# Second tile's energies in two other PSUM banks, earlier statistics and keys, in a fused cross-attention and mixture-of-experts kernel

### What does this kernel compute?

```python
x = x + xattn(layernorm(x), ctx)              # x (16, 64, 512), ctx (16, 64, 128)
x = x + ffn(layernorm(x))

# xattn: batch of 16 maps of 64 channels; Wq, Wk, Wv, Wskip are 64 x 64
energy = einsum('bcn,bcm->bnm', Wq @ up, Wk @ down) / 8
attention = softmax(energy, axis=-1)
result = Wskip @ up + einsum('bnm,bcm->bcn', attention, Wv @ down)

# ffn: 8 experts of 512 x 512, the two best of each token
logits = x @ W_gate + b_gate
_, top_idx = top_k(logits, 2)
y_all = relu(einsum('bsd,edh->bseh', x, W_e) + b_e)
y = take_along_axis(y_all, top_idx[..., None], axis=2).mean(axis=2)
```

### Which lines change?

The energies of tile 1 go to the banks `gate_bank` and `acc` instead of the two halves of `energy`, so they no longer wait for the exponentials of tile 0. `skip(0)`, which writes `acc`, waits for the exponentials of tile 1 and moves behind the transposes of tile 0. On TensorE the order becomes energies(1), keys and values of group 1, `gate_sum`, energies(2), transposes of tile 0, `skip(0)`, values(0). VectorE takes the statistics of tile 3, the row maxima of tile 1, the copy of the keys of group 1 and the norm of tile 2 (which ScalarE did before) ahead of the division of tile 0. Of the two high parts of weights that ScalarE made ahead of the exponentials of tile 1, one is made behind the last copy of `turned`, and the other later. The loads keep their order.

```diff
-        HI_START, HI_ROUTE, HI_GATHER, HI_EACH = 2, 12, 9, 2
+        HI_ROUTE, HI_GATHER, HI_EACH = 12, 9, 2
...
+        def energy_of(t, j):
+
+            return (gate_bank, acc)[j][:] if t == 1 else energy[:, j, :]
...
             root1(2)
+            root1(3)
...
             exps(0, lambda: kv_copy(0, slice(2, 4)))
-            norm1(2)
-            split_hi(HI_START)
             exps(1)
...
                 if t == NT - 1:
+                    split_hi(1)
                     parts_copy(NT - 3)
...
             norm1(1)
-            stats1(2)
-            mean_var1(2)
+            for t in (2, 3):
+                stats1(t)
+                mean_var1(t)
             v.wait_ge(consts, N_CONST)
             v.tensor_reduce(pick[:], ...).then_inc(pick_done, 1)
+            row_max(1, 0)
+            row_max(1, 1)
+            kv_copy(1)
+            norm1(2)
             normalise(0)
...
-                if after:
+                if before and after:
                     row_max(t + 1, 0)
                     row_max(t + 1, 1)
-                if t == 0:
-                    kv_copy(1)
...
                 if after:
                     normalise(t + 1)
+                if t == 0:
+                    stats1(4)
+                    mean_var1(4)
...
             def energies(t):
                 pe.wait_ge(xn_done, t + 1)
                 pe.wait_ge(kv_sb, t // 2 + 2 if t >= 2 else 1)
-                if t >= 1:
+                if t == 2:
+                    pe.wait_ge(exp_done, PAIR)
+                elif t >= 3:
                     pe.wait_ge(exp_done, PAIR * t)
...
             def skip(t):
                 if t == NT - 1:
                     pe.wait_ge(exp_done, PAIR * NT)
-                elif t >= 1:
+                elif t == 0:
+                    pe.wait_ge(exp_done, PAIR * 2)
+                else:
                     pe.wait_ge(acc_used, t)
...
             energies(1)
             keys_values(1)
+            gate_sum()
+            energies(2)
+            turn_probs(0)
             skip(0)
-            turn_probs(0)
-            gate_sum()
             for t in range(NT - 2):
-                energies(t + 2)
+                if t:
+                    energies(t + 2)
                 values(t)
```

More of the change, by code:

```diff
@@ L422, in root1 @@
                 pool.tensor_tensor(rstd[:, t, :], mv[:, t, 1:2], power[:], ALU.pow).then_inc(rstd_done, 1)
-                if t >= 2:
+                if t >= 3:
                     pool.wait_ge(rstd_done, t + 1)
@@ L451, in _ @@
                     root2(t - 1)
-                for i in range(3 if t == 0 else t + 4, min(t + 5, NT)):
-                    root1(i)
+                if t + 4 < NT:
+                    root1(t + 4)
                 if t >= 1 and t - 1 not in ACT_NORM2:
@@ L531, in exps @@
                         q = j * NCH + c
-                        ins = act.activation(probs[:, t % 2, c, j, :], energy[:, j, c * M:(c + 1) * M], ACT.Exp,
+                        ins = act.activation(probs[:, t % 2, c, j, :], energy_of(t, j)[:, c * M:(c + 1) * M], ACT.Exp,
                                              bias=negmax[:, t % 2, q:q + 1], accum_out=rowsum[:, t % 2, q:q + 1])
@@ L565, in norm1 @@
             def norm1(t):
-                act.wait_ge(shift_done, t - 1)
+                act.wait_ge(shift_done, t - 2)
                 if t >= NXN:
@@ L665, in row_max @@
                 v.tensor_reduce(negmax[:, t % 2, NCH * j:NCH * (j + 1)],
-                                energy[:, j, :].rearrange("p (q m) -> p q m", m=M), AX.X, ALU.max,
+                                energy_of(t, j).rearrange("p (q m) -> p q m", m=M), AX.X, ALU.max,
                                 negate=True).then_inc(negmax_done, 1)
@@ L792, in _ @@
                     mean_var2(t - 1)
-                for i in range(3 if t == 0 else t + 4, min(t + 5, NT)):
-                    stats1(i)
-                    mean_var1(i)
+                if before and t + 4 < NT:
+                    stats1(t + 4)
+                    mean_var1(t + 4)
                 if t == 1:
@@ L970, in energies @@
                         r = slice(j * C, (j + 1) * C)
-                        mm = pe.matmul(energy[:, j, c * M:(c + 1) * M], xn[r, t % NXN, c * P:(c + 1) * P],
+                        mm = pe.matmul(energy_of(t, j)[:, c * M:(c + 1) * M], xn[r, t % NXN, c * P:(c + 1) * P],
                                        kv[r, t // 2, t % 2, :], start=True, stop=True)
```

### Where does the old version spend its time?

How to read it: one execution, slowest core, us unless ns; L and a number is a source line. 1 busy time by engine, 2 the same in 40 slices (tenths; PEclk the granted TensorE clock), 3 DMA queues, 4 the chain that set the end, 5 groups by cost and what they waited for, 6 DMA issues and landing times.

```text
span 148.5 us, 2992 instructions
## 1 busy us (share of the span) xinstructions
PE 130.7 (88%) x812; PEld 88.5 (60%) x812; DVE 104.9 (71%) x241; ACT 86.9 (59%) x253; POOL 85.8 (58%) x111
## 2 busy tenths in 40 slices
PE   6875999999999987796869999999999999999800
PEld 2344754654555443442348888888888888888600
DVE  0486998998899878699875997788887754533300
ACT  1369989998997945799924775444333334333110
POOL 7422339676678604000678588788788786445550
PEclk9999999999999999999999999999999999999995
DMA  3799999999033300796557558498889589636641
GB/s 77 256 369 343 390 387 385 388 387 362 29 141 146 143 0 0 265 265 262 191 159 248 171 82 154 122 150 150 162 147 172 140 146 135 80 35 97 87 66 17
DMA packets 14643, 27.11 MB, mean 183 GB/s; under 512 B 2848, under 2 KB 3872, under 8 KB 14496
## 3 DMA queue, kind: packets, MB, share of 16 engines
q0 software_dynamic: 4480, 9.44, 34.4%
q1 hardware_dynamic: 9504, 16.77, 31.4%
q10 hardware_dynamic: 640, 0.67, 1.6%
HBM read 18.49 MB, written 9.44 MB: 188 GB/s over the span
## 4 chain that ended last, share of the span: by engine, by line
PE 74%; ACT 10%; DMA 6%; issue 3%; DVE 2%; ACTq 1%; POOL 1%; POOLq 0%; DVEq 0%
PE energy L1117 37%; PE turned L1107 6%; PE energy L971 5%; PE turned L992 5%; PE bank L983 5%; PE bank L1000 5%; ACT w_hi L562 4%; DMA res<-in_x_dram 4%; PE bank L1017 3%; DMA xg<-normed_rows,gather_i 2%; ACT probs L532 2%; PE bank L1030 1%; PE bank L956 1%; PE bank L948 1%; ACT hi_token L608 1%
## 5 line engine op out<-in xcount | busy, mean ns | idle before, releaser
L481 POOL DMA_INDIRECT out_dram<-ysb,scatter_i x20 | 31.7, 1583 | 14.9 <-ACT ysb L623 11.9
L616 ACT CAST xgT_hi<-turned 128x512 fp32r<-128x512 f32 x20 | 11.7, 587 | 34.7 <-PE turned L1107 34.7
L465 POOL DMA_INDIRECT xg<-normed_rows,gather_i x20 | 20.7, 1034 | 17.5 <-DVE gather_i L866 11.7
L890 DVE TENSOR_TENSOR ysb<-energy,b_rep 128x512 f32<-128x512 f32 x20 | 13.8, 691 | 18.3 <-PE energy L1117 18.3
L532 ACT ACTIVATE probs<-energy,negmax 128x128 f32<-128x128 f32 x64 | 22.5, 378 | 4.9 <-DVE negmax L665 4.9
L1117 PE MATMUL energy<-w_hi,xgT_hi 128*128 x80 | 23.4, 414 | 0.4 <-ACT xgT_hi L616 0.4
L755 DVE TENSOR_TENSOR w_lo<-w_raw,w_hi 128x512 fp32r<-128x512 f32 x32 | 21.6, 682 | 0.7 <-issue 0.7
L1117 PE MATMUL energy<-w_hi,xgT_lo 128*128 x80 | 21.9, 395 | 0.0
L1117 PE MATMUL energy<-w_lo,xgT_hi 128*128 x80 | 21.5, 391 | 0.0
L562 ACT CAST w_hi<-w_raw 128x512 fp32r<-128x512 f32 x32 | 17.4, 618 | 0.0
L1117 PEld LDWEIGHTS energy<-w_hi,xgT_lo 128*128 128x128 f32 x80 | 15.0, 188 | 3.5
(11 more groups left out here) (139 smaller groups left out, 189.7 us busy)
## 6 DMA issues: line engine op xcount, KB each, us to landing
w_raw<-in_L_ffn_W_e_dram SPq DMA_DIRECT2D x8, 1024.0 KB, 12.6
out_dram<-res SPq DMA_DIRECT2D x8, 256.0 KB, 4.7
normed_rows<-xn SPq DMA_DIRECT2D x8, 256.0 KB, 2.1
b_rep<-in_L_ffn_b_e_dram SPq DMA_DIRECT2D x1, 1536.0 KB, 7.0
res<-in_x_dram SPq DMA_DIRECT2D x1, 1024.0 KB, 10.9
res<-in_x_dram ACTq DMA_DIRECT2D x2, 256.0 KB, 4.2
res<-in_x_dram SPq DMA_DIRECT2D x1, 512.0 KB, 5.9
b_rep<-in_L_ffn_b_e_dram SPq DMA_DIRECT2D x1, 512.0 KB, 4.1
```

Of the source, the lines that this page charges most:

```text
L465: pool.indirect_dma_start(xg[:, j % NX, :], None, rows2, bass.IndirectOffsetOnAxis(gather_i[:, j:j + 1], 0)).then_inc(gathered[j % NX], 16)
L481: pool.indirect_dma_start(out, bass.IndirectOffsetOnAxis(scatter_i[:, j:j + 1], 0), ysb[:, j % NG, :], None, bounds_check=TOKENS - 1, oob_ ...
L890: v.tensor_tensor(ysb[:, j % NG, :], energy[:, j % 2, :], b_rep[:, bass.ds(e, 1), :].rearrange("p b h -> p (b h)"), ALU.add).then_inc(y_bi ...
```

### What were the times without the change?

| what | value |
|---|---|
| time, median of 3 (lowest to highest) | 150.77 us (149.87 to 151.52) |
| the profiled execution: its time / its span | 150.26 us / 148.5 us |
| TensorE matmul, busy share of the span | 88% |
| VectorE / ScalarE / GpSimd, busy share | 71% / 59% / 58% |
| share of the chain that ended last: TensorE / ScalarE / DMA | 74% / 10% / 6% |
| busy in 7.5 to 12.7 us (5.2 us long): TensorE / VectorE / ScalarE | 2.55 / 3.46 / 3.78 us |
| busy in 12.7 to 17.9 us: TensorE / VectorE / ScalarE | 5.17 / 4.94 / 4.86 us |
| busy in 17.9 to 23.65 us: TensorE / VectorE / ScalarE | 5.75 / 5.56 / 5.16 us |
| granted TensorE clock in each of these three stretches | 1.00 |
| DMA share of those stretches | 1.07 / 1.00 / 1.05 |

### What did the forecast say?

TensorE was taken to bound the kernel where the change acts; 1.35 us from the gate sum's wait and 0.2 us for ScalarE, with nothing for the moved weight part, led to 152.3 us, slower by 1.0%, range 150.6 to 154.3 us.

### Faster or slower?

Slower: a run takes 2.0% more time than it did.

| | before | changed |
|---|---|---|
| median of ten executions (lowest to highest) | 152.02 us (149.87 to 156.0) | 154.35 us (152.91 to 155.55) |
| profiled execution: its time / its span | 150.26 / 148.5 us | 155.05 / 153.3 us |
| mean granted TensorE clock of it | 0.987 | 0.964 |

The ratio is 1.0196 with a 95% interval of 1.0139 to 1.0252: by it the change costs 2.0%, about 3.0 us (0.0196 x 152.02). The ratios of this document compare the faster executions of each kernel alone, and leave out those far above the fastest of their kernel, so they differ from the quotients of the medians: these two medians lie 2.33 us, 1.5%, apart. The two profiled executions lie further apart, 4.8 us. That of before is near the fast end of its ten, and that of the changed kernel near the slow end of its own, so sizes from this one pair of traces are larger than those of the medians.

What follows compares the result with a forecast made beforehand.

Steps and rivals of the forecast that it cites:

- the first mechanism: TensorE's queue, attention loop: the early gate sum waits for both gate loads, the later landing at about 16.5 us, holding all behind it.
- The energies of tile 1, no longer held by the exponentials of tile 0, remove TensorE's wait.: TensorE before 12.73 us: energies(1) can start near 10.5 us; with group 1's keys and values TensorE is done near 12.9 us.
- The gate sum waits for its loads, which land near 16.5 us.: TensorE's queue after group 1's keys and values: the later gate load, issued at 7.86 us, takes 8.6 us.
- The sum of the steps behind it, each at its duration of before: TensorE, gate sum to values(0): 16.46 + 0.79 + 1.09 + 1.02 + 1.01 + 1.01 = 21.38 us against 20.03 us, 1.35 us later.
- the fall of the clock: TensorE behind some 3.6 us of idling: a lower granted clock would add 1 to 2 us, stretching the range upward.
- 0.2 us for ScalarE, whose work comes later too.: ScalarE, idle from about 15.7 us: the norm of tile 3 and exponentials of tile 2 come later, adding 0.2 us.
- The weight part moved to the end of the attention part costs nothing.: Tail of the attention part: the moved weight part falls in a 1.58 us ScalarE gap before the residual's copy, costing nothing.
- The strongest way to the other side, that the gate loads come in time.: TensorE's queue: loads land early enough, energies(2) start near 15 us, values(0) end near 19.1 us, 0.9 us earlier; 149.9 us.

### Why the prediction missed

The prediction had the direction and the first mechanism right and the size too small: 152.3 us, 1.5 us above the median of before, against 154.35 us, 2.33 us above it by the medians and 3.0 us by the ratio. The main cause of the measured 2.0% is that the gate sum, moved ahead of the energies of tile 2, holds TensorE's queue until its loads land, and that TensorE's clock halves in that idle stretch. In the trace TensorE waits 3.3 us for the load of `b_gate` and then runs 5.8 us of work at a granted clock of 0.50. With the gate sum alone put back the kernel took 0.9923 of the kernel before; with matmuls that compute nothing put in front of the gate sum, the wait kept and the clock held at 1.00, it took 1.0053; as changed it takes 1.0196.

- **The energies of tile 1, no longer held by the exponentials of tile 0, remove TensorE's wait.** Held: they started at 11.29 us and not at 12.73 us, though the rows of tile 1 came 0.8 us later in that execution. With the gate sum back in its old place behind the skip product the rest of the change gains 0.8% (0.4 to 1.2%).
- **The gate sum waits for its loads, which land near 16.5 us.** Held: it started at 16.98 us. The 0.5 us come from the issue: the queue took 2.83 us over the load of `W_gate` (1.69 us before), so that of `b_gate` went out at 8.66 us and not at 7.86 us, and took 8.3 us instead of 8.6 us.
- **The sum of the steps behind it, each at its duration of before: 1.35 us later at the end of tile 0's product with the values.** This step failed. The sum took the clock as 1.00, although it had TensorE idle for 3.6 us just ahead. It left the fall of the clock to the range, at 1 to 2 us that no row was named for, and that price was too small as well. The gate sum, the energies of tile 2 and the transposes of tile 0 took 5.78 us and not 2.90 us, 2.88 us more. With the idle matmuls, at a clock of 1.00, the same three took 3.17 us, so 2.61 us of it are the clock's. The other 0.27 us are the gate sum's own: there it took 1.06 us, where 0.79 us had been summed. In the profiled pair the account closes: 1.35 (as summed) + 0.52 (later landing) + 0.27 (gate sum) + 2.61 (clock) + 0.02 (skip product) = 4.77 us, by which that product ended later. Over all executions the idle matmuls that hold the clock win back about 2.2 us.
- **0.2 us for ScalarE, whose work comes later too.** Not there: from the end of tile 0's product with the values to the end both profiled executions take 128.5 us. ScalarE does wait longer, 5.46 us before its first copy of transposes, but TensorE stays the bound.
- **The weight part moved to the end of the attention part costs nothing.** Held, by the same 128.5 us.
- **The strongest way to the other side, that the gate loads come in time.** It was priced at 0.994 of before (149.9 / 150.77). Where the wait was taken away, the kernel was faster, as this way says: 0.9923 with the gate sum moved back, and 0.9801 (0.9726 to 0.9875) with the gate loads issued first, more than was priced. But in the changed kernel the loads kept their order, and the sum of issue and landing had already ruled this way out.
- **The starting point.** The forecast stood on the median of three executions, 150.77 us; ten gave 152.02 us. That is 1.25 us of the missing 2.05 us in absolute time. It says nothing of the change; the difference between the kernels (1.0% foretold, 1.5% by the medians, 2.0% by the ratio) is the fairer measure of the step that failed.

### What carries over to other kernels?

An engine with a fixed order is held by whatever stands at its head: before a small operation is moved forward, add issue time and landing time of everything it waits for, and compare that with its new start, however small the load. If the sum leaves TensorE idle as long as here (3.3 us), take half clock for the work right behind into the sum itself, not only into the range. Where such a wait can't be avoided, matmuls that compute nothing in front of it bought back 1.4% here; issuing the small loads ahead of the large ones removed the wait itself.

### What did the runs show of the hardware?

The 4 KB load of `b_gate` took 8.6 us from issue to landing in the kernel before, and 8.3 us in the changed kernel, while the large loads kept the DMA share at about 1.05; issued ahead of two of them, 2 MB together, the same load took 5.8 us. The subsection "Two DMAs through the same engine are not ordered" of "DMA: Bandwidth & Descriptors" in the Trainium skill says that within one queue of one DMA engine descriptors start in order. The shorter landing fits that, but no run here shows the queue itself.

How long TensorE is idle did not alone decide whether the clock fell. In the profiled execution of before it stayed at 1.00 through 2.68 us of idleness at 10.05 to 12.73 us (start and end, length in us; busy us and instructions of TensorE, its weight loads, VectorE, ScalarE and GpSimd; granted clock; DMA share; GB/s):

```profile
10.05:12.73 2.68, 0.00 (x1) 0.03 (x1) 1.37 (x5) 2.67 (x16) 1.04 (x3) 1.00 1.05 384
```

It was low behind a stall of 2.33 us in nearly the same place, in the kernel before with nothing but its gate sum moved ahead (the first row below), and behind a wait of 1.15 us that ended at 7.49 us, in the changed kernel with its gate loads issued first (the second):

```profile
12.95:16.71 3.76, 3.76 (x24) 2.78 (x25) 2.67 (x5) 2.98 (x10) 0.00 (x0) 0.55 1.08 354
```

```profile
7.50:12.04 4.54, 4.54 (x28) 3.10 (x28) 3.52 (x8) 2.58 (x14) 1.08 (x4) 0.62 0.98 314
```

And it differs between executions of one kernel: over the later executions of before the mean granted clock went from 0.94 to 0.986, and the highest of these clocks belongs to the fastest of them (150.62 us), the lowest to the slowest (156.29 us). None of the changed kernel's executions was above 0.975. What decides in a given execution stays open.
